# Four stored chunks per pair instead of three, copied by VectorE instead of ScalarE

**Trace summary.** One profiled execution on the slowest core, in us unless ns is written; L12 is line 12 of the kernel. 1 busy time (PEld: TensorE's weight loads), 2 busy tenths in 40 slices (PEclk: granted clock), 3 DMA queues, 4 the chain that ended last, 5 costly groups with the idle time before them and its releaser, 6 DMA issues.

```text
span 2826.6 us, 42574 instructions
## 1 busy us (share of the span) xinstructions
PE 2619.4 (93%) x14468; PEld 1414.4 (50%) x14468; DVE 2337.7 (83%) x4039; ACT 2368.1 (84%) x2978; POOL 1678.9 (59%) x772
## 2 busy tenths in 40 slices
PE   2999999999999999999999999999999999999998
PEld 0555555555555555555555444444444444444444
DVE  7776767777777767777755999999999999999998
ACT  4777777787877777777874999999999999999997
POOL 3666666666667666666563655565556555555554
PEclk9999999999999999999999999999999999999999
DMA  8999998999989898999994599999999999999997
GB/s 282 254 242 260 243 264 242 256 247 242 261 248 255 240 265 239 263 243 250 253 243 141 221 352 355 374 351 365 362 352 354 348 348 359 381 357 368 358 351 281
DMA packets 701095, 824.68 MB, mean 292 GB/s; under 512 B 472240, under 2 KB 560432, under 8 KB 700976
## 3 DMA queue, kind: packets, MB, share of 16 engines
q1 hardware_dynamic: 700976, 823.19, 90.7%
HBM read 456.13 MB, written 249.56 MB: 250 GB/s over the span
## 4 chain that ended last, share of the span: by engine, by line
ACT 26%; issue 26%; POOL 19%; DMA 12%; PE 11%; DVE 5%; SPq 1%; POOLq 0%; ACTq 0%; DVEq 0%
DMA arena<-arena 8%; ACT arena L944 8%; POOL arena L748 8%; POOL arena L758 5%; ACT arena L925 5%; POOL arena L788 4%; DMA y_sb<-y_scratch 3%; ACT y_ps L951 3%; ACT g_ps L951 3%; ACT arena L939 3%; ACT xbuf L812 2%; POOL arena L764 2%; DVE arena L665 2%; PE y_ps L1035 1%; PE y_ps L1037 1%
## 5 line engine op out<-in xcount | busy, mean ns | idle before, releaser
L748 POOL TENSOR_TENSOR arena<-xbuf,arena 128x896 f16<-128x896 f32 x224 | 548.8, 2462 | 384.0 <-ACT arena L827 371.1
L1049 PE MATMUL g_ps<-arena 128*128 128x256 f16 (+2 forms) x4480 | 768.2, 322 | 7.2 <-DMA arena<-arena 7.2
L788 POOL TENSOR_TENSOR arena<-arena 128x896 f16<-128x896 f32 x176 | 415.1, 2358 | 538.5 <-DVE arena L665 538.5
L1049 PEld LDWEIGHTS g_ps<-arena 128*128 128x128 f16 x4480 | 439.6, 98 | 338.2 <-issue 22.3
L812 ACT ACTIVATE xbuf<-xbuf,coef 128x448 f32<-128x448 f32 (+1 forms) x640 | 530.1, 901 | 0.0
L1035 PE MATMUL y_ps<-arena,d_hi 128*128 128x448 f16 x1472 | 520.3, 353 | 0.0
L1037 PE MATMUL y_ps<-arena,d_lo 128*128 128x448 f16 x1472 | 520.3, 353 | 0.0
L1036 PE MATMUL y_ps<-arena,d_hi 128*128 128x448 f16 x1472 | 520.3, 353 | 0.0
L418 DVE BATCH_NORM_STATS2 x_stats<-xbuf 128x6 f32<-128x448 f32 x896 | 488.2, 609 | 9.2 <-DMA xbuf<-x 9.2
L463 DVE TENSOR_TENSOR arena<-xbuf,arena 128x896 f16<-128x896 f32 (+1 forms) x160 | 297.9, 1862 | 113.4 <-ACT arena L827 104.5
L827 ACT CAST arena<-xbuf 128x1792 f16<-128x1792 f32 (+1 forms) x160 | 364.5, 2278 | 0.1
(11 more groups left out here) (123 smaller groups left out, 4764.9 us busy)
## 6 DMA issues: line engine op xcount, KB each, us to landing
xbuf<-x SPq DMA_DIRECT2D x154, 1792.0 KB, 12.0
out<-xbuf SPq DMA_DIRECT2D x96, 1792.0 KB, 13.4
xbuf<-x SPq DMA_DIRECT2D x140, 896.0 KB, 5.9
y_scratch<-y_sb SPq DMA_DIRECT2D x48, 896.0 KB, 7.9
y_sb<-y_scratch SPq DMA_DIRECT2D x32, 896.0 KB, 17.1
out<-xbuf SPq DMA_DIRECT2D x32, 896.0 KB, 9.6
arena<-y_scratch SPq DMA_DIRECT2D x16, 896.0 KB, 18.9
arena<-arena SPq DMA_TRANSPOSE x128, 8.8
```

The lines of the kernel that those rows point to most:

```text
L748: last = p.tensor_tensor(at[:, 1, ct:ct + step], xbuf[:, h, ct:ct + step, unit_cols(u)], at[:, 0, ct:ct + step], ALU.subtract)
L788: p.tensor_tensor(split[:, (NF * j + r) % SPLITS, 1, CH:CT], g2[:, (NF * j + r) % 2, CH:], split[:, (NF * j + r) % SPLITS, 0, CH:CT], ALU. ...
L1049: return t.matmul(out, left, right, start=start, stop=False, skip_group_check=True)
```

**Old kernel.**

- median of 3 runs: 2830.12 us (2829.53 to 2831.98)
- profiled execution: 2828.45 us, span 2826.6 us
- busy, share of the span: PE 93%, DVE 83%, ACT 84%, POOL 59%
- granted TensorE clock: 0.993
- DMA: 824.68 MB, mean 292 GB/s
- DMA queue q1, share of 16 engines: 90.7%

**Computes.**

```python
# x: (32, 512, 56, 56) f32
v = group_norm(x, 32 groups)                       # per image, eps 1e-5
kernel = conv[idx],  idx[o, i] = i + o             # 512 x 512 Hankel matrix out of 1023 taps
y = einsum('bchw,oc->bohw', v, kernel)             # 1x1 convolution
y = (y - mean(y)) * rsqrt(var(y) + 1e-5)           # batch norm: mean, var over images and pixels
out = x + relu(y * gamma + beta)
```

**Patch.**

`SPILLED` gets a fourth chunk, 12 (chunk 5 of the second image of a pair), so that each image stores chunks 5 and 6; 10 chunks per pair are formed in the second pass instead of 11. The orders of the second pass (`TRIPS`: which chunks share a transfer; `RELU_AT`, `ADD_AT`: after which formed chunk the ReLU and the addition of a stored one stand) are laid out for that. In the first pass the copies of stored y move from ScalarE to VectorE, ahead of the moments of the same row.

```diff
--- before.py
+++ after.py
@@ -16,13 +16,13 @@
 BN_EPS = 1e-5
 G_SCALE = 64.0
 W_MAX = 1024.0
-SPILLED = (5, 6, 13)
-KEPT = ((1, 2), (2,))
-TRIPS = ((0, 1), (2, 3), (4,), (7, 8), (5, 6), (9, 10), (13,), (11, 12))
+SPILLED = (5, 6, 12, 13)
+KEPT = ((1, 2), (1, 2))
+TRIPS = ((0, 1), (5, 6), (2, 3), (4,), (7,), (8, 9), (12, 13), (10, 11))
 TRIP_LAG = 2
-RELU_AT = (((0, 0),), ((0, 1),), ((0, 2),), ((0, 3),), ((1, 0),), ((1, 1),), ((1, 2),), ((1, 3),),
-           ((2, 0), (2, 1)), ((2, 2), (2, 3)), ())
-ADD_AT = {4: 0, 8: 1, 10: 2}
+RELU_AT = (((0, 0), (0, 1)), ((0, 2), (0, 3)), ((1, 0), (1, 1)), ((1, 2), (1, 3)), ((2, 0), (2, 1)), ((2, 2), (2, 3)),
+           ((3, 0),), ((3, 1), (3, 2)), ((3, 3),), ())
+ADD_AT = {2: 0, 4: 1, 6: 2, 9: 3}
 UNIT_CHUNKS = ((0, 1), (4,), (5,), (2, 3), (6,))
 TURNED = (0, 3)
 DIRECT = (1, 2, 4)
@@ -465,14 +465,29 @@
 
             def count_y(j, h, row):
                 m, d = 2 * j + h, row // CH
-                stored = d in KEPT[h]
-                for place in range(2 * (row % CH), 2 * (row % CH) + 2):
-                    ot, ps = ORDER[place], banks[place][:, 0:N]
-                    if stored:
+                places = range(2 * (row % CH), 2 * (row % CH) + 2)
+                if d in KEPT[h]:
+                    keep_y(j, h, d, places)
+                for place in places:
+                    ot, source = ORDER[place], banks[place][:, 0:N]
+                    if d in KEPT[h]:
                         dve.wait_ge(y_moved, kept(j, h, d, place))
+                        source = y_sb[:, keep_slot(h, d), ot, :]
                     else:
                         dve.wait_ge(y_done, TILES * m + CT * d + place + 1)
-                    v.bn_stats(y_stats[:, h, ot, d, :], y_sb[:, keep_slot(h, d), ot, :] if stored else ps).then_inc(y_counted, 1)
+                    v.bn_stats(y_stats[:, h, ot, d, :], source).then_inc(y_counted, 1)
+
+            def keep_y(j, h, d, places):
+
+                m, k, slot = 2 * j + h, KEEPS.index((h, d)), keep_slot(h, d)
+                uses = [i for i in range(NSP) if i % YS == slot]
+                if places[0] == 0 and (uses[0] < k or not (type(j) is int and j == 0)):
+                    dve.wait_ge(y_out[slot], 16 * (len(uses) * j + uses.index(k)))
+                    h0, d0 = KEEPS[k - YS if uses[0] < k else uses[-1]]
+                    dve.wait_ge(y_counted, TILES * (2 * j - (0 if uses[0] < k else 2) + h0) + CT * (d0 + 1))
+                for place in places:
+                    dve.wait_ge(y_done, TILES * m + CT * d + place + 1)
+                    v.tensor_copy(y_sb[:, slot, ORDER[place], :], banks[place][:, 0:N]).then_inc(y_moved, 1)
 
             def y_moments(m, h):
                 dve.wait_ge(y_counted, TILES * (m + 1))
@@ -838,27 +853,10 @@
                     act.wait_ge(*freed(j, h, d, place + 1))
                 a.copy(banks[place + 1][:, 0:N], banks[place][:, 0:N]).then_inc(seeded, 1)
 
-            def keep_y(j, h, row):
-
-                d, m = row // CH, 2 * j + h
-                slot, first = keep_slot(h, d), type(j) is int and j == 0
-                for place in range(2 * (row % CH), 2 * (row % CH) + 2):
-                    act.wait_ge(y_done, TILES * m + CT * d + place + 1)
-                    if place == 0:
-                        k = KEEPS.index((h, d))
-                        uses = [i for i in range(NSP) if i % YS == slot]
-                        if uses[0] < k or not first:
-                            act.wait_ge(y_out[slot], 16 * (len(uses) * j + uses.index(k)))
-                            h0, d0 = KEEPS[k - YS if uses[0] < k else uses[-1]]
-                            act.wait_ge(y_counted, TILES * (2 * j - (0 if uses[0] < k else 2) + h0) + CT * (d0 + 1))
-                    a.copy(y_sb[:, slot, ORDER[place], :], banks[place][:, 0:N]).then_inc(y_moved, 1)
-
             def window(j, h, ahead=True):
                 j1, h1 = after(j, h)
 
                 sum_hi(j, h, 2)
-                if not begins(j, h):
-                    keep_y(j + h - 1, 1 - h, ROWS - 1)
                 normalise(j, h, 3)
                 seed(j, h, 1)
                 make_hi(j, h, 3)
@@ -876,8 +874,6 @@
                 seed(j, h, 3)
                 if ahead:
                     make_hi(j1, h1, 0)
-                if 1 in KEPT[h]:
-                    keep_y(j, h, 2)
 
                 if ahead:
                     normalise(j1, h1, 1)
@@ -889,18 +885,12 @@
 
                 if ahead:
                     sum_hi(j1, h1, 1)
-                if 1 in KEPT[h]:
-                    keep_y(j, h, 3)
                 seed(j, h, 5)
 
                 if ahead:
                     normalise(j1, h1, 2)
-                keep_y(j, h, ROWS - 2)
-                if ahead:
                     seed(j1, h1, 0)
                     make_hi(j1, h1, 2)
-                else:
-                    keep_y(j, h, ROWS - 1)
 
             def prepare2():
                 act.wait_ge(coef_saved, B)
```

**Outcome.** The kernel now needs 4.1% less time.

The changed kernel takes 2716.76 us (median; 2715.84 to 2717.97); the kernel before takes 2830.21 us beside it. The ratio is 0.9593 (95% interval 0.9582 to 0.9604), a gain of 113 us. It lies within the range of the prediction, but not where the prediction put it.

A forecast was written before the change was run, and what follows sets the result against it. It took TensorE, held up by ScalarE's copies, to bound the first pass, and VectorE and ScalarE the second, with DMA filling up: 2830 - 32 - 53 = 2745 us, range 2695 to 2800.

The forecast's parts named there:

- the first pass was to give 32 us: First pass: copies moved to VectorE, less the fourth store's price, give a net 2 us a pair, 32 us.
- the second was to give 53 us: Second pass: one formed chunk becomes a stored one, taken as 3.3 us a pair, 53 us.
- TensorE was never seen waiting for the banks of those chunks whose y VectorE only counts in PSUM: First pass: no waits on VectorE's statistics of unstored tiles, so VectorE copying stored tiles there should remove most copy waits.
- about 70 us in these waits: First pass: TensorE's waits for ScalarE's copies of stored y, 4.4 us a pair, some 70 us over 16 pairs.
- 2 to 3 us a pair for the fourth store: First pass: one more chunk, 0.92 MB, on DMA engines already 0.93 busy costs an estimated 2 to 3 us a pair.
- Forming 10 chunks instead of 11: Second pass: swapping a formed for a stored chunk saves 4.5 us a pair on VectorE, 3.0 on ScalarE.
- the view of the DMA as a total to be filled: Second pass: 32 chunks moved instead of 31 make 76.8 us of DMA busy time a pair, so it fills up.
- The forecast's slower case: Both passes: truly full DMA engines delay transposes and x reloads, losing 1 us a pair each, about 2860 us; slower 0.05.

**Why the prediction was right on the whole, and wrong in both passes.**

The total was forecast at 2745 us and measured at 2716.76. Two errors of opposite sign stand behind that: the first pass was to give 32 us and gave 87, the second was to give 53 us and gave 24. That they cancel to 28 us is luck.

**The main cause.** In the first pass TensorE waited for PSUM banks whose y ScalarE copied late. Moving the copy to VectorE alone, with three chunks stored as before, took 2741.51 us against 2832.61 beside it, and ended the first pass at 1416 instead of 1503 us: that part of the change made 87 of the 113 us. TensorE's waits of 48.8 us in 1000 for these copies went, and it was busy 400 of 400 us where it had been 379.66. The prediction expected this because TensorE was never seen waiting for the banks of those chunks whose y VectorE only counts in PSUM, at the same place in its order; that step held.

**Why the copies were late.** Not because ScalarE was overloaded: with the copies on VectorE and 16 idle copies per pair put on ScalarE in their place, the kernel took 2717.59 us, as without them. They stood behind other work in ScalarE's order: four normalisations of 2.71 us together, a cast of 3.17 us, or a cast that waited 2.18 us for GpSimd. With the copies left on ScalarE but moved ahead of that work, the first pass ended at 1448.6 us and the waits fell from 48.8 to 0.8 us in 1000. So the order makes about 55 of the 87 us. The other 32 came only with the copies on VectorE. With them on ScalarE TensorE still waited 11.6 us in 1000 for transposes and 3.3 for VectorE; why the transposes come late there, and whether another order on ScalarE would mend it, stays open.

**What failed in the first pass.** The prediction saw about 70 us in these waits and took off 2 to 3 us a pair for the fourth store, since the DMA engines were 0.93 busy. That term was wrong: the first pass ended at 1416.3 us with three stores and at 1416.1 with four, and three quarters of the stored bytes left out made it only 3.7 us shorter. The share of DMA time rose to 1.01, and TensorE waited for it only 0.6 us in 1000: the transposes took 9.3 us to land where they had taken 8.6, and were still ahead of need. So the fourth store had no price here that could be measured. The 70 us themselves were low, as the pass gained 87: they are read from the matmuls' waits, and TensorE's weight loads waited longer for the same copies, 57.9 us in 1000 against 48.8, which is 84 us over 16 pairs.

**What failed in the second pass.** Forming 10 chunks instead of 11 was to save 3 to 4.5 us a pair on ScalarE and VectorE (48 to 72 us), and 3.3 with the DMA engines filling up, 53 us. Measured were 24 us (1.5 a pair). The engines' saving was sized well: with reloads of x issued ahead of the two loads of stored y that had stood before them, and all bytes as they were, the second pass fell from 1299.0 to 1270.3 us, 53 us under the kernel before. The step that failed is the view of the DMA as a total to be filled, 76.8 us of busy time a pair: it took no account of which transfer stands ahead of which. What cost 29 us was one transfer: the new order of transfers puts two loads of y, wanted only by the next pair, between the store that follows the addition of stored chunk 6 and the reload of chunks 10 and 11. The reload stood 16 to 17 us on the chain of waits, and ScalarE waited 2.8 us per pair for it (30.7 us in 900). Taking three quarters of the y bytes away gave nearly the same (1273.9 us); it too shortens what stands ahead of that reload. That on each DMA engine "descriptors are consumed in ring order", as the Trainium skill says (DMA: Bandwidth & Descriptors, Queues, rings and completion order), fits what the swap of the order did.

**The way to the other side.** The forecast's slower case was that full DMA engines delay both passes, about 2860 us. A slower kernel exists, but for another reason: four stored chunks with the copies left on ScalarE took 2850.21 us (ratio 1.0058, 1.0036 to 1.0080). The second pass then has its 24 us, and the first is 48 us longer, since the fourth chunk adds a late copy per pair (42 waits in 1000 us, 71.6 us in all, against 33 and 48.8). Of the two places tried for the copies, the fourth chunk pays only with the copies on VectorE.

**What to carry to other kernels.**

When TensorE waits for a bank, look at what stands ahead of the copy in its engine's order, not at that engine's busy share: here a copy behind a wait for a third engine came late on an engine that was 78% busy, and earlier places in the order gave 55 of the 87 us that another engine gave. Before a DMA share near 1 is taken as a limit, follow the chain through one period: if it always runs through the same transfer, look at which transfers are issued ahead of it and who needs those. When an added store or load is priced, price the transfer that ends up behind it.

**What the runs showed of the hardware.**

- A DMA share of 0.93 was no measure of the room left. In the first pass the same engines then moved 279 instead of 249 GB/s with the share at 1.01, and TensorE waited less than before.
- In the second pass 385 to 388 GB/s were moved between HBM and SBUF over stretches of 400 us once the order was changed, against 356 to 358 before. The Trainium skill gives about 358 GB/s per core as the side of HBM that binds such transfers, a stack's 716 GB/s shared by two cores (DMA: Bandwidth & Descriptors, Where 436 GB/s comes from). The kernel before ran at just that rate, which could make it look bound there. With one core at work the runs show more, 385 to 388 GB/s.
- 94.3 us per 1000 of additional copies on ScalarE, which the changed kernel keeps 77% busy in the first pass (307.55 of 400 us), changed the time by nothing that can be measured: 2717.59 against 2716.76 us.
